# The dt * x product of a group's first pair moved from VectorE to GpSimd, with its transposes and B further on

**Profiler page.** One profiled execution on the slowest core, in us unless ns is written; L12 is line 12 of the kernel. 1 busy time (PEld: TensorE's weight loads), 2 busy tenths in 40 slices (PEclk: granted clock), 3 DMA queues, 4 the chain that ended last, 5 costly groups with the idle time before them and its releaser, 6 DMA issues. The chain is left out here.

```text
span 2934.7 us, 50220 instructions
## 1 busy us (share of the span) xinstructions
PE 2694.4 (92%) x20242; PEld 1888.7 (64%) x20242; DVE 2766.6 (94%) x1662; ACT 2191.3 (75%) x3966; POOL 2623.3 (89%) x907
## 2 busy tenths in 40 slices
PE   2898999999999989899999999999989999949999
PEld 1676767677676767676767677666767676734443
DVE  7899999999999999999999999999999999967776
ACT  3868796978787877878787969787878878634443
POOL 6799999999999999999999999999999998944453
PEclk9999999999999999999999999999999999979999
DMA  5002020202010110102020202010100102036664
GB/s 142 2 1 87 2 87 2 87 2 82 7 59 30 44 44 15 74 1 87 2 87 1 87 2 87 2 58 30 58 30 30 58 2 87 1 113 217 223 220 172
DMA packets 43527, 177.70 MB, mean 61 GB/s; under 512 B 7273, under 2 KB 9073, under 8 KB 35122
## 3 DMA queue, kind: packets, MB, share of 16 engines
q1 hardware_dynamic: 29714, 136.36, 12.4%
q10 hardware_dynamic: 11552, 37.85, 3.9%
q0 software_dynamic: 2048, 0.53, 0.5%
HBM read 106.01 MB, written 67.63 MB: 59 GB/s over the span
## 5 line engine op out<-in xcount | busy, mean ns | idle before, releaser
L413 POOL TENSOR_TENSOR s_hs<-s_hs,cbc 128x2048 f32<-128x2048 f32 x512 | 2311.9, 4558 | 72.5 <-DVE s_hs L815 69.6
L815 DVE TENSOR_TENSOR_SCAN s_hs<-da,slot 128x1024 f32<-128x1024 f32 x1024 | 2254.5, 2265 | 22.1 <-PE slot L646 20.0
L512 ACT ACTIVATE da<-dtt,s_aneg 128x508 f32<-128x508 f32 x2048 | 1284.4, 706 | 30.2 <-DVE s_hs L815 26.3
L646 PE MATMUL slot<-diag,u_tok 64*128 64x256 f32 x8192 | 1173.3, 406 | 95.9 <-DVE s_hs L815 86.1
L675 PE MATMUL yp<-s_ident,s_hs 128*128 128x128 f32 x8192 | 1121.7, 281 | 9.7 <-POOL s_hs L413 8.8
L675 PEld LDWEIGHTS yp<-s_ident,s_hs 128*128 128x128 f32 x8192 | 887.0, 142 | 307.6 <-issue 252.1
L646 PEld LDWEIGHTS slot<-diag,u_tok 64*128 64x128 f32 x8192 | 715.5, 188 | 369.5 <-DVE s_hs L815 186.3
L964 POOL TENSOR_TENSOR w<-v,m 128x1024 f32<-128x1024 f32 x64 | 150.5, 2351 | 178.6 <-DVE m L1111 178.6
L448 ACT ACTIVATE ez<-pp,knee 128x1024 f32<-128x1024 f32 x64 | 71.1, 1110 | 248.6 <-PE pp L683 248.5
L532 ACT ACTIVATE diag<-id,bmat 128x64 f32<-128x64 f32 x1024 | 250.7, 336 | 0.0
L1039 PE MATMUL acc<-s_wq,qt 128*128 128x512 bf16 x1024 | 243.6, 381 | 0.0
(11 more groups left out here) (152 smaller groups left out, 1331.9 us busy)
## 6 DMA issues: line engine op xcount, KB each, us to landing
cbc<-c_scratch SPq DMA_DIRECT2D x64, 1024.0 KB, 4.6
h_scratch<-h2o SPq DMA_DIRECT2D x16, 2048.0 KB, 6.8
h_in<-h_scratch ACTq DMA_DIRECT2D x64, 512.0 KB, 4.5
out_h<-o SPq DMA_DIRECT2D x64, 512.0 KB, 4.3
s_hs<-in_ffn_wT ACTq DMA_DIRECT2D x8, 512.0 KB, 8.9
s_eraw<-in_lora_down,s_idx POOLq DMA_INDIRECT x64, 3.8
s_wst<-part SPq DMA_DIRECT2D x6, 129.5 KB
c_scratch<-ct SPq DMA_DIRECT2D x16, 32.0 KB, 1.6
```

Source lines behind the costliest of these rows:

```text
L413: nc.gpsimd.tensor_tensor(h, h, cbc[:, 4 * n:4 * n + 4, :].rearrange("p n (b t) -> p b n t", b=GB), ALU.mult).then_inc(p_ready, 1)
L512: m = nc.scalar.activation(da[:, gi % NDA, :, i, 1:SEQ], dtt[:, (k // 2) % 2, k % 2, :].rearrange("p (b t) -> p b t", b=GB)[:, :, 1:SEQ], ...
L646: m = nc.tensor.matmul(to[:, :, half * HALF:(half + 1) * HALF], ut[rows, (k // 2) % 2, 2 * pr + half, (k % 2) * P:(k % 2 + 1) * P], diag[r ...
L815: nc.vector.tensor_tensor_scan(hs[:, u % NHS, :], da[:, (u // 2) % NDA, 2 * (u % 2):2 * (u % 2) + 2, :, :].rearrange("p b n t -> p (b n t) ...
```

**Old kernel.**

| | before |
|---|---|
| time, median of 3 | 2938.88 us (2938.05 to 2939.72) |
| the profiled execution | 2936.5 us, span 2934.7 us |
| PE busy | 2694.4 us (92%) |
| DVE busy | 2766.6 us (94%) |
| POOL busy | 2623.3 us (89%) |
| ACT busy | 2191.3 us (75%) |
| DVE scan, L815 | x1024, 2254.5 us busy |
| DVE product ux, L835 | x128 of 128x512, 81.2 us busy |
| POOL product with C, L413 | x512, 2311.9 us busy, 4558 ns each |
| ACT first softplus op, L448 | x64, 1110 ns each |
| PE granted clock | 0.984 |

**Task.**

```python
h = down_rows(x) @ lora_up                      # rank 16
xn = layernorm(h)
xp = xn @ x_proj_w.T                            # dt_in (32), B (16), C (16)
dt = softplus(dt_in @ dt_proj_w.T + dt_proj_b)
dA = exp(dt[..., None] * A);  dBx = dt[..., None] * B[:, :, None, :] * xn[..., None]
for t in tokens:  h_t = dA_t * h_t + dBx_t;  y_t = sum_n(h_t * C_t)
h = h + y + D * xn
out = h + fp8_linear(layernorm(h))              # 1024 x 1024, a later stage
```

**Modification.** At ScalarE's granule 25 the x of the next group's first pair is copied from PSUM to a new SBUF tile `xs` (`x_out`). GpSimd multiplies it by dt after its granule 26 (`u_mul`), where VectorE did it after unit 49. The transposes stand at unit 55 (51 before), the copy of u at granule 28 (27), B at unit 57 (54) and its copy at granule 30 (29). The products of the other three pairs stay on VectorE.

```diff
@@ -59,20 +59,21 @@
 
 PE_Z = {2: 1, 19: 2, 33: 3, 45: 4}
 PE_X = {6: 1, 23: 2, 37: 3, 49: 4}
-PE_U = {8: 1, 25: 2, 39: 3, 51: 4}
-PE_E, PE_G, PE_R, PE_C, PE_B = 14, 16, 28, 30, 54
+PE_U = {8: 1, 25: 2, 39: 3, 55: 4}
+PE_E, PE_G, PE_R, PE_C, PE_B = 14, 16, 28, 30, 57
 ACT_SP = {2: 1, 10: 2, 17: 3, 23: 4}
-ACT_UT = {6: 1, 14: 2, 21: 3, 27: 4}
+ACT_UT = {6: 1, 14: 2, 21: 3, 28: 4}
 ACT_ROWS, ACT_ET, ACT_E, ACT_VAR, ACT_R, ACT_C = 4, 3, 8, 10, 15, 16
 ACT_Y = {1: 6, 5: 7, 9: 0, 13: 1, 17: 2, 21: 3, 25: 4, 29: 5}
 ACT_STATS = {5: 0, 6: 1, 7: 2, 8: 3}
 DVE_MAX = {4: 1, 21: 2, 35: 3, 47: 4}
-DVE_UX = {6: 1, 23: 2, 37: 3, 49: 4}
+DVE_UX = {6: 1, 23: 2, 37: 3}
+ACT_X, POOL_UX = 25, 26
 DVE_VAR = 16
 DVE_FAR = {10: 0, 11: 1, 12: 2, 13: 3}
 SETUP_ROWS, PROLOGUE_ROWS = 20, 36
 POOL_GATHER = {1: 0, 2: 1, 5: 2, 6: 3}
-ACT_B = 29
+ACT_B = 30
 ACT_DIAG = {31: (0, 1), 0: (2, 3), 1: (4, 5), 2: (6, 7)}
 POOL_SPLIT, POOL_RSTD = 3, 9
 
@@ -297,6 +298,7 @@
         da = sb("da", [P, NDA, GB, 4, SEQ], FP32)
         h2o = sb("h2o", [P, GB, DIM], FP32)
         junk = sb("junk", [P, 2, DIM], FP32)
+        xs = sb("xs", [P, 2 * GT], FP32)
         hs, wq = s["hs"], s["wq"]
         slot = pb("slot", [P, 2, 2 * GT], FP32)
         pp = pb("pp", [P, 2 * GT], FP32)
...
@@ -403,6 +405,18 @@
                 pool.wait_ge(r_full, ahead)
                 split(esc[:, :, :], 1, ahead, 11)
 
+            def u_mul(p, ahead):
+
+                pool.wait_ge(x_copied, ahead)
+                for bp in range(2):
+                    tokens = "p (r b h t) -> p r b h t"
+                    m = nc.gpsimd.tensor_tensor(
+                        ux[:, :, :].rearrange("p j (r h b t) -> p (j r) h b t", r=2, h=2, b=2)[:, :, :, bp, :],
+                        xs[:, :].rearrange(tokens, r=4, b=2, h=2)[:, :, bp, :, :],
+                        dtt[:, p % 2, :, :].rearrange("p j t -> p (j t)").rearrange(tokens, r=4, b=2, h=2)[:, :, bp, :, :],
+                        ALU.mult)
+                m.then_inc(ux_ready, 1)
+
             def cmul(g, gi):
 
                 n, at = gi % NQ, 2 * gi % NHS
@@ -424,6 +438,8 @@
                         split_job(g + 1)
                     if gi == POOL_RSTD:
                         rstd_job(g + 1)
+                    if gi == POOL_UX:
+                        u_mul(g * PAIRS + PAIRS, g + 1)
 
             nc.gpsimd.memset(mhalf[:, :], -0.5)
             nc.gpsimd.memset(one[:, :], 1.0)
@@ -457,6 +473,13 @@
                 if not (isinstance(p, int) and p < 2):
                     act.wait_ge(v_full, p * PAIR_UNITS - PAIR_UNITS)
                 nc.scalar.activation(ut[:, side, :, :], pp[:, :].rearrange("p (r c) -> p r c", r=4), ACT.Copy).then_inc(ut_ready, 1)
+
+            def x_out(p, ahead):
+
+                act.wait_ge(x_full, p + 1)
+                if ahead > 1:
+                    act.wait_ge(ux_ready, p - PAIRS + 1)
+                nc.scalar.activation(xs[:, :], pp[:, :], ACT.Copy).then_inc(x_copied, 1)
 
             def rows_out(ahead):
 
@@ -588,6 +611,8 @@
                         et_out(g + 1, 1)
                     if gi == ACT_C:
                         ct_out(g + 1)
+                    if gi == ACT_X:
+                        x_out(g * PAIRS + PAIRS, g + 1)
                     if gi == ACT_B:
                         b_out(g + 1)
                     if gi == GRANULES - 1:
```

More of the change, by code:

```diff
@@ L307, in scan_stage @@
                  "diag_ready et_ok res_done c_stored h2_stored mean_ready sq_ready far_done zero_ok eg_ok dve_chain1 "
-                 "const_ok wscaled wq_ok id_ok vsum_ok b_ready id2_ok rows_ok rows_mid rows_late").split()
+                 "const_ok wscaled wq_ok id_ok vsum_ok b_ready id2_ok rows_ok rows_mid rows_late x_copied").split()
         (da_ready, v_full, scanned, p_ready, r_done, y_read, z_full, sp_a, sp_b, sp_ready, dt_ready, x_full, ux_ready,
@@ L311, in scan_stage @@
          diag_ready, et_ok, res_done, c_stored, h2_stored, mean_ready, sq_ready, far_done, zero_ok, eg_ok, dve_chain,
-         const_ok, wscaled, wq_ok, id_ok, vsum_ok, b_ready, id2_ok, rows_ok, rows_mid, rows_late) = (sem(n) for n in names)
+         const_ok, wscaled, wq_ok, id_ok, vsum_ok, b_ready, id2_ok, rows_ok, rows_mid, rows_late, x_copied) = (sem(n) for n in names)
         pool_chain, gathered, eraw = (s[n] for n in ("pool_chain", "gathered", "eraw"))
```

**Outcome.** New time over old: 1.0635, so slower.

The changed kernel takes 3124.61 us (median of 4 runs, 3123.1 to 3127.15) against 2938.47 us for the kernel before in the same comparison: 1.0635 times, 95% interval 1.0622 to 1.0648. That is 186 us more, or 12.4 us for each of the 15 handoffs from a group to the next. The profiled execution's span is 3122.0 us.

The account below looks back on a forecast made before the run. The prediction took VectorE to bound the scan stage, with a handoff chain through GpSimd, TensorE and ScalarE now on the path: fifteen groups of 10.5 us make 158 us over 2938.9, so 3096 us, range 3020 to 3120 us.

Parts of the forecast that it names:

- The gain that the change promises: Scan stage: VectorE no longer makes the next group's first product, 1.2 us, 15 times, worth 18 us.
- The stall ahead of scan 56: Group handoff on VectorE: scan 56 starts 9.6 us after scan 53 ended, where two scans take 4.4.
- the 9.6 us: Scan 53's end to scan 56's start: granule 26 4.5, product 2.4, transposes 1.1, slot of unit 56 1.2 us.
- ScalarE's chain without slack: Handoff on ScalarE: nothing from u's copy to VectorE's dt product has slack, so that product moves 10.5 us later.
- the row: ScalarE's work from u full near 1163.3 through copies, granules, diagonals and softplus to the dt product at 1200.2.
- The load of GpSimd: GpSimd's added product, 2.4 us more per group, was said to hide inside the handoff's delay.
- the time at which u is full: Handoff, ahead of ScalarE's copy of u: u full near 1163.3, where that copy was at 1149.4 before.
- GpSimd was taken to start granule 26 as scan 53 ended: GpSimd at the handoff: granule 26 may start only when scan 53 has ended, takes 4.5 us, then the product.
- TensorE's jobs behind the wait: TensorE behind GpSimd's product: transposes of unit 55 at 1.1 us, then the slot of unit 56 at 1.2 us.

**Why the direction was right and the time was too low.**

**The main cause.** At each of 15 handoffs the next group's first u comes late, and ScalarE passes the lateness on. It needs 35.4 us from the start of its copy of u to the end of the next softplus, with no wait in it, and VectorE can't make its dt product before that. From the end of scan 53 (the second scan of the granule that GpSimd multiplies just ahead of u) to that dt product it was 33.4 us before the change and 46.3 us after: 12.9 us more, or 11.7 with the 1.2 us that VectorE saves taken off, of the 12.4 us measured per handoff.

Two things make u late: its later position, and TensorE's wait for GpSimd's product, which GpSimd begins only after a whole granule of 4.5 us that itself needs scan 53. With the transposes, B and their copies moved alone, and the product left on VectorE, the copy of u started 3.5 us after scan 53, where it had started 6.7 us ahead of its end, and the kernel took 3032.8 us: 92 us more than before. With the product on GpSimd as well, but two granules earlier, so that nobody waits for it, the copy again started at 3.5 us, and the kernel took 3017.7 us: relieving VectorE gave 15 us back. The changed kernel, where the copy starts at 10.9 us, is 107 us slower than that: this is the wait, with 15 us in it for TensorE's fallen clock. (These differences share their ends, so that they add up to the loss is no check on them.)

**The gain that the change promises** was put at 18 us, 1.2 us of VectorE's time 15 times. It exists: the kernel with the product early on GpSimd was 15 us faster than the one with the same positions and the product on VectorE.

**The stall ahead of scan 56** was forecast from orders alone: GpSimd's granule 26 can't start before scan 53 ends, and the transposes stand ahead of the next slot. It was there, 8.3 us of VectorE's time where the forecast had 5.2 us of idle (9.6 - 4.4). The four parts that it gives for the 9.6 us make 9.2 (4.5 + 2.4 + 1.1 + 1.2). The forecast did not add this stall to ScalarE's lateness, and the runs bear that out: with spare transposes in TensorE's gap the stall got 1.6 us shorter, the copy of u came 0.9 us earlier, and the kernel gained 1.0 us per handoff. No run takes the stall away and leaves u as late.

**ScalarE's chain without slack** was read from one wait of 0.66 us ahead of the dt product. It held: from the copy of u to the end of softplus it was 35.4 us in the changed kernel, with the positions alone, with the product earlier, and with TensorE kept busy. With two granules made ahead of the copy (transposes at unit 58) it was 31.5 us. Before the change it was 40.1 us, so some slack stood between the copy of u and the diagonals: of the 10.2 us by which the positions alone delayed u, 5.5 reached the dt product, while the 7.4 us more of the changed kernel came through in full. The forecast put the row at about 37 us (1163.3 to 1200.2), 1.5 us too long; its parts (1.0 + 7.5 + 0.6 + 15.7 + 7.5 + 3.3) make 35.6 us, and the rest is rounding up. It put the dt product before at 1189.7, where the trace has 1189.5.

**The load of GpSimd** was said to hide. The same copy and product on a spare tile, with nobody waiting, cost 13 us, and VectorE's waits grew in the early groups, where GpSimd also issues gathers, and hardly later. So this step was a little too kind.

**The time itself missed:** 3096 us was forecast, with 3120 as the upper end, and 3124.6 came, 12.4 us per handoff for 10.5. The step that failed is the time at which u is full. The forecast has it at 1163.3, which is 8.4 us after scan 53 would end (1156.1 less the 1.2 us saved); it was 10.9 us. The path was right, and two parts of this term were mis-sized:

- GpSimd was taken to start granule 26 as scan 53 ended. It still worked on the granule before and started 1.8 us later. Before the change it was 0.6 us behind at this point already. It had run back to back since its work of granule 9, 17 granules, and could not follow the 1.2 us by which VectorE now came earlier: in both kernels it starts granule 26 some 16.1 us after VectorE's last dt product ahead of it. The saving on VectorE turned into backlog on GpSimd.
- TensorE's jobs behind the wait were priced at the durations before. After 6.3 us of idleness its granted clock was 0.5, and the transposes took 1.97 us for 1.04, 0.9 us more ahead of u. The slot took 1.80 for 1.13, which delays scan 56 and not u. With spare transposes in the gap the clock stayed at 1.00 and the kernel took 3110.3 us, 15 us less. The Trainium skill, "TensorE: Matmul & The Clock Gate", under "What's actually happening", has it that "the default state is throttled, and activity releases the throttle"; by that rule, a wait put in front of TensorE is paid again in the jobs behind it, and the trace agrees, with 0.50 behind the gap.

With 0.1 us more for the product itself these make 2.8 us, and the 0.4 us by which the 9.6 us stand above their parts had covered some of it: 2.4 to 2.5 us too little. The row of ScalarE, 1.5 us too long, hid more than half of that.

The rest was left out of the sum: VectorE's product for the pair behind the late dt waits for x. In the handoff shown that was 1.4 us, and over the whole kernel these waits went from 12.3 to 22.6 us, 0.7 us per handoff. TensorE had stood idle for 6.9 us for `et`, which ScalarE makes behind softplus, and x was computed at a granted clock of 0.5 to 0.8. It is the same lateness once more.

Contention between GpSimd and VectorE is not in it. The Trainium skill, "GPSIMD Engine Reference", section "Specifications", lists contention with VectorE instructions that have two SBUF inputs. The scans have one of theirs in PSUM, and their mean was 2265 ns before, 2266 in the changed kernel and 2264 with the spare work: the traces agree with it, as the scans did not get longer.

**What to carry to other kernels.**

Before a product is moved to another engine, write down when that engine can start it, which is after the job that it stands behind and any backlog, and what stands behind the consumer in the consumer's own order. Here the move saves 1.2 us on the bounding engine, but where the product stands u comes 7.4 us later than with the same product two granules earlier, and that cost 107 us in 15 handoffs. If the engine that takes the product runs back to back already, time saved ahead of it does not reach it. A job's position counts as much as its engine. A handoff from one stage or group to the next has a chain of its own; a small wait at its end (0.66 us here) says that its last part is already critical. Look for the point from which its engine no longer waits: what comes later than that comes out in full.

**What the runs showed of the hardware.**

TensorE's granted clock was 1.00 ahead of its 6.3 us of idleness and 0.5 behind it, and the work behind the gap ran nearly twice as long (1.97 for 1.04 us). The 44 spare transposes took 4.97 us of otherwise idle time and won 15 us over 15 gaps; the clock read 1.00 all through, with the 1.5 us of idleness that remained. GpSimd's product with its strided view took 1.26 us for 128x512, by size what its contiguous product takes (4.55 us for 128x2048, or 1.14 for a quarter, and 0.1 us more).
